# Second quarter's logits ahead of the last weighing, its ranks behind four packings, and a third kind of last tile

## The diff under test

Four edits. On TensorE logits(1) moves from behind the last project to ahead of the last weigh, and ranks_of(1) from behind 16 of the 32 packing steps to behind 4. On ScalarE route(1, 1), which serves those logits, moves up by three copies. On VectorE route(1) stands ahead of shares(3, ...). In the expert stage the rows are counted in units of 32 instead of 64; a last tile of up to 256 rows is of kind 1 as before, 257 to 288 is a new kind, 289 to 320 is the kind that took 257 to 320, and 321 and up is a full tile as before.

```diff
@@ -63,11 +63,11 @@
 XS = RING - CC
 MAX_COUNT = -(-N // T)
 MAX_TILES = (2 * N + E * (T - 1)) // T
-UNIT = 64
+UNIT = 32
 PER = T // UNIT
-PER_B = 10
+PER_B = 12
 PER_M = -(-(1 << PER_B) // PER)
-TAILS = ((2, 4 * UNIT), (3, 5 * UNIT))
+TAILS = ((2, 8 * UNIT), (3, 9 * UNIT), (3, 10 * UNIT))
 REGION = N + T + P
 PAD = T + P
 HIDE = 1e6
@@ -1071,8 +1071,8 @@
             one_hots(0)
             variance_of(2, 0)
             plan_rest()
+            route(1)
             shares(3, 3 * QT, NT)
-            route(1)
             spread_of(2, 0)
             then_who, k_who = names(0)
             spread(then_who, k_who)
@@ -1122,7 +1122,7 @@
             link(dve.tensor_scalar(plan_i[:, 1], plan_i[:, 0], UNIT.bit_length() - 1, None, ALU.logical_shift_right))
             link(dve.tensor_scalar(plan_f[:, 1], plan_i[:, 1], float(PER), None, ALU.max))
             link(dve.tensor_scalar(plan_i[:, 0], plan_f[:, 1], float(PER - 1), float(PER_M), ALU.add, ALU.mult))
-            dve.tensor_scalar(plan_i[:, 1], plan_f[:, 1], float(PER_M), None, ALU.mult)
+            dve.tensor_scalar(plan_i[:, 1], plan_f[:, 1], 1.0, float(PER_M), ALU.add, ALU.mult)
             link(dve.tensor_scalar(plan_i[:, 0], plan_i[:, 0], PER_B, None, ALU.logical_shift_right))
             link(dve.tensor_scalar(plan_i[:, 1], plan_i[:, 1], PER_B, None, ALU.logical_shift_right))
             link(dve.tensor_copy(plan_f[:, 2], plan_i[:, 0]))
@@ -1132,7 +1132,8 @@
             link(dve.tensor_copy(plan[:, 1], plan_f[0:1, 0]))
             link(dve.tensor_copy(plan[:, 3], plan_f[0:1, 3, E - 1:E].to_broadcast([1, E])))
             link(dve.scalar_tensor_tensor(plan_f[:, 4], plan_i[:, 1], -float(PER), plan_f[:, 1], ALU.mult, ALU.add))
-            link(dve.tensor_scalar(plan_f[:, 5], plan_f[:, 4], TAILS[0][1] / UNIT + 0.5, None, ALU.is_gt))
+            link(dve.tensor_scalar(plan_f[:, 5], plan_f[:, 4], TAILS[1][1] / UNIT + 0.5, None, ALU.is_gt))
+            link(dve.scalar_tensor_tensor(plan_f[:, 5], plan_f[:, 4], TAILS[0][1] / UNIT + 0.5, plan_f[:, 5], ALU.is_gt, ALU.add))
             link(dve.scalar_tensor_tensor(plan_f[:, 6], plan_f[:, 4], 0.5, plan_f[:, 5], ALU.is_gt, ALU.add))
             link(dve.scalar_tensor_tensor(plan_f[:, 7], plan_i[:, 1], 4.0, plan_f[:, 6], ALU.mult, ALU.add))
             link(dve.scalar_tensor_tensor(plan_f[:, 8], plan_f[:, 0], float(1 << PACK_B), plan_f[:, 7], ALU.mult, ALU.add))
@@ -1384,6 +1385,7 @@
                     ranks_of(0)
             project(NT - 2, NT)
             plan_products()
+            logits(1)
             weigh(NT - 1, GT - 1)
             project(NT - 1, NT)
 
@@ -1442,10 +1444,9 @@
                 pe.matmul(psR[:, 0, 0:E], tri[:], oh_p[:, 2].rearrange("p t e -> p (t e)"), start=True, stop=True)
                 pe.matmul(psR[:, 1, 0:E], ones[:], oh_p[:, 2].rearrange("p t e -> p (t e)"), start=True, stop=True).then_inc(rankp_ps[i], 1)
 
-            logits(1)
-            pack_part(0, 0, NT // 2)
+            pack_part(0, 0, NT // 8)
             ranks_of(1)
-            pack_part(0, NT // 2, NT)
+            pack_part(0, NT // 8, NT)
             logits(2)
             ranks_of(2)
             query_packed(0)
@@ -1660,6 +1661,7 @@
                 step(t, t % GT)
             act.wait_ge(z_ps, NT - 1)
             act.copy(z_all[:, NT - 2, :], psQ[:, C:2 * C]).then_inc(z_copied, 1)
+            route(1, 1)
             act.wait_ge(y_ps, NT + GT)
             act.copy(yT_sb[:].rearrange("p k c -> p (k c)"), psY[:, 0:C]).then_inc(y_used, 1)
             act.wait_ge(z_ps, NT)
@@ -1702,7 +1704,6 @@
                 wait_alone(act, lgp_ps[i], at)
                 act.copy(lg_p[:, 0, 0, :], psL[:, 0:E]).then_inc(lgp_ready[i], 1)
 
-            route(1, 1)
             root(2, 0)
             route(2, 0)
             query_packed(0)
```

## The program it belongs to

```python
def gnn(h, adjacency, Wq, Wk, Wv):            # h: (4096, 256)
    q, k, v = h @ Wq.T, h @ Wk.T, h @ Wv.T
    mask = adjacency.T                          # True with probability 0.000488
    scores = jnp.where(mask, q @ k.T, -1e30)
    attn = jnp.where(mask, jax.nn.softmax(scores, axis=1), 0.0)
    return attn @ v

def ffn(h, W_router, W1, b1, W2, b2):           # E 8, C 256, H 1024
    probs = jax.nn.softmax(h @ W_router, axis=-1)
    topk_p, topk_i = jax.lax.top_k(probs, 2)
    topk_p = topk_p / topk_p.sum(axis=-1, keepdims=True)
    combine = (jax.nn.one_hot(topk_i, 8) * topk_p[..., None]).sum(axis=1)
    out = 0
    for e in range(8):
        out = out + combine[:, e:e + 1] * (jax.nn.relu(h @ W1[e] + b1[e]) @ W2[e] + b2[e])
    return out

x = x + gnn(layernorm(x), adj, Wq, Wk, Wv)
x = x + ffn(layernorm(x), W_router, W1, b1, W2, b2)
```

## The kernel as it stood

| | |
|---|---|
| time, median of three runs | 804.13 us |
| the profiled execution's own time | 802.89 us |
| its span | 801.2 us |
| TensorE matmul busy | 670.7 us (84%) |
| VectorE busy | 548.6 us (68%) |
| ScalarE busy | 418.4 us (52%) |
| GpSimd busy | 422.9 us (53%) |
| mean granted TensorE clock | 0.903 |
| granted clock in tenths, 40 slices of 20 us | 9558999999999975565699999999999999999997 |

### Its profile

The page is one execution under the profiler, slowest core; times in us unless marked ns, Lnnn a source line. Parts: engine busy times, 40 slices in busy tenths (PEclk is TensorE's granted clock), DMA queues, the critical chain, the costliest instruction groups (busy, mean ns, idle before and its releaser), DMA issues.

```text
span 801.2 us, 19173 instructions
## 1 busy us (share of the span) xinstructions
PE 670.7 (84%) x5772; PEld 611.5 (76%) x5773; DVE 548.6 (68%) x1884; ACT 418.4 (52%) x1056; POOL 422.9 (53%) x452
## 2 busy tenths in 40 slices
PE   2439999999998890651699999999999999999994
PEld 1438888888887760541599999989989899999993
DVE  8827667878678879535675776767777776675553
ACT  2625665676766540331555465555655655555552
POOL 2077777777667748777214433444344434444334
PEclk9558999999999975565699999999999999999997
DMA  9991554355311312469524241333423433113111
GB/s 291 283 249 43 146 149 111 79 144 152 129 39 42 134 58 87 146 217 305 170 87 125 82 165 58 113 125 102 143 62 112 144 104 119 61 60 93 54 60 49
DMA packets 90102, 97.93 MB, mean 122 GB/s; under 512 B 10027, under 2 KB 79029, under 8 KB 89900
## 3 DMA queue, kind: packets, MB, share of 16 engines
q1 hardware_dynamic: 71548, 62.39, 26.0%
q0 software_dynamic: 18480, 34.66, 14.2%
HBM read 81.85 MB, written 31.13 MB: 141 GB/s over the span
## 4 chain that ended last, share of the span: by engine, by line
PE 74%; DVE 9%; ACT 6%; issue 4%; DMA 3%; POOL 2%; SPq 1%; POOLq 0%; DVEq 0%; ACTq 0%
PE psE L1509 16%; PE psY L1300 8%; PE psE L1511 8%; PE psH L1498 8%; PE psH L1499 8%; PE psH L1500 8%; PE psQ L1289 4%; PE psQ L1310 3%; PE codes L1263 2%; PE psT L1272 2%; PE psH L1482 2%; PE psL L1340 2%; ACT xT L1590 1%; DVE stats L676 1%; POOL expert_in L545 1%
## 5 line engine op out<-in xcount | busy, mean ns | idle before, releaser
L517 POOL DMA_INDIRECT nbr<-xn_rows,idx x160 | 164.2, 1026 | 90.8 <-issue 81.4
L1509 PE MATMUL psE<-w_parts,h_hi 128*128 128x512 f32 x552 | 202.6, 401 | 0.0
L1754 ACT ACTIVATE z_all<-psH,b1T 128x384 f32<-128x384 f32 x192 | 112.4, 585 | 162.8 <-PE psH L1500 162.8
L1203 DVE TENSOR_TENSOR h_lo<-z_all,h_hi 128x384 fp32r<-128x384 f32 x192 | 106.6, 558 | 95.6 <-ACT h_hi L1755 90.9
L1511 PE MATMUL psE<-w_parts,h_lo 128*128 128x256 f32 x552 | 154.7, 280 | 0.0
L601 POOL DMA_INDIRECT out<-y_out,tok_now x72 | 74.2, 1030 | 109.1 <-DVE y_out L1179 92.9
L1498 PE MATMUL psH<-x_hi,w_hi 128*128 128x384 f32 (+2 forms) x384 | 124.9, 325 | 4.1 <-DVE x_lo L1158 2.3
L1499 PE MATMUL psH<-x_lo,w_hi 128*128 128x384 f32 (+2 forms) x384 | 125.3, 326 | 0.0
L1500 PE MATMUL psH<-x_hi,w_lo 128*128 128x384 f32 (+2 forms) x384 | 124.8, 325 | 0.0
L1509 PEld LDWEIGHTS psE<-w_parts,h_hi 128*128 128x128 f32 x552 | 103.7, 188 | 19.2
L1755 ACT ACTIVATE h_hi<-psH,b1T 128x384 fp32r<-128x384 f32 x192 | 111.2, 579 | 0.0
(11 more groups left out here) (353 smaller groups left out, 1156.6 us busy)
## 6 DMA issues: line engine op xcount, KB each, us to landing
w_raw<-in_L_ffn_W SPq DMA_DIRECT2D x16, 1024.0 KB, 5.8
x_in<-expert_in SPq DMA_DIRECT2D x25, 390.0 KB, 4.0
adj_even<-in_adj SPq DMA_DIRECT2D x4, 2048.0 KB
late<-in_adj SPq DMA_DIRECT2D x4, 2048.0 KB
expert_in<-pad_row SPq DMA_DIRECT2D x8, 520.0 KB, 6.4
x_all<-in_x SPq DMA_DIRECT2D x4, 1024.0 KB, 8.9
xn_rows<-z_all SPq DMA_DIRECT2D x4, 1024.0 KB
out<-x_all SPq DMA_DIRECT2D x4, 1024.0 KB, 6.8
```

Source lines behind the costliest of these rows:

```text
L517: pool.indirect_dma_start(nbr[:, u * K + k, :], None, xn_rows, bass.IndirectOffsetOnAxis(ap=idx[:, u, k:k + 1], axis=0), bounds_check=ROW0 ...
L1203: dve.tensor_tensor(h_lo[:, hc, :], h_f[:, hc, :], h_hi[:, hc, :].bitcast(F32), ALU.subtract).then_inc(hl_ready, 1)
L1509: pe.matmul(psE[:, q, :], h_hi[:, hc, m], w2_parts[:, b, hc].rearrange("p s c -> p (s c)"), start=(hc == 0), stop=False)
L1754: act.activation(h_f[:, hc, :], psH[:, hc % RING, 0:T], ACT.Relu, bias=b1T[:, e * HC + hc:e * HC + hc + 1])
```

## A guess before measuring

GpSimd was taken to bound the kernel between about 270 and 380 us, TensorE from there. Gains of 2.5 + 1.5 - 0.4 = 3.6 us, minus a little for what hides, gave 800.9 us, range 798.4 to 803.5.

## On the chip

New time over old: 1.0562, so slower.

The changed kernel takes 849.04 us (846.66 to 851.03, four runs) against 803.35 us; the ratio is 1.0562, with an interval of 1.053 to 1.0594. That is 45.7 us more, where 800.9 us had been forecast.

What follows compares the result with a forecast made beforehand.

Steps and rivals of the forecast that it cites:

- An extra branch for eight experts: Expert stage: one more branch for each of eight experts was to cost perhaps 0.4 us.
- The shorter tails: Expert stage: two or three of five tails fit in 288 columns, at 0.6 us a tail, saving 1.5 us.
- The routing: Second quarter's positions come earlier, so GpSimd's scatter and whole series start 1.5 to 4 us earlier, 2.5 us likely.
- GpSimd's unbroken series: GpSimd's indirect transfers, 291.95 to 379.85 us with only issue gaps, were taken to hold up the first x_in tile.
- the GpSimd series would hide a later end of the packing: Routing: the packing's end and the names behind it may come 1 us later, at no cost.
- The clock during the delayed weighing: Routing on TensorE: ranks near 284.5 us at full clock, about 287 us if the clock falls there.
- The strongest way to the other side: Clock falls in weighing, ranks no earlier, packing ends 3 us later, no tail fits 288: 806.8 us; slower had 0.05.

## Review

### Why the prediction was wrong

The main cause: the loop over pairs of experts has eight bodies, each the code of one tile, in TensorE's program instead of six, and with that it is no longer kept between rounds but fetched again. The proof is the kernel before with two added bodies that never run: 843.88 us in one run against 804.99 us (19 runs between 800.3 and 806.17 us), with 28.1 us of issue waits where an expert begins and 66 packets on the instruction queue instead of 34. The same two bodies behind the loop cost nothing measurable (805.72 us in one run, 35 packets); one of them inside costs 31.4 us (835.67 us in one run against 804.31 us). So it is the loop's length that matters and not the program's. What runs adds a smaller part: with the new kinds in use and the old routing the kernel took 846.88 us, its waits 35.0 us in all against 28.1 us with bodies that never run.

Point by point:

- **An extra branch for eight experts at 0.4 us.** This is the step that failed. It priced the new kind as a branch and not as code in a loop. Measured alone, kinds and units took 846.88 us (ratio 1.0534, 1.0488 to 1.0579). No run isolates a branch without a body. The changed kernel took 45.7 us more; in the profiled executions its longer issue waits are 33 us (35.0 against 1.8 us), and the rest is mainly the clock. Over the expert stage the granted clock was 0.93 against 0.98, for it was at 0.50 for about 4 us behind the long waits, and the three groups of first products were busy 389.3 us against 375.0 us. The trace of before had a hint that was not read: the instruction queue brings nothing behind 510 us, where three of the loop's four rounds are still to be run or finished, so the loop was being kept. The runs show that what is kept has a limit.
- **The shorter tails, 1.5 us.** Mechanism right, size too small: four tails of five fit in 288 columns, not two or three, and each gains 0.76 us instead of 0.6 us, 3.0 us in all (seen in the kernel without the kind of 320 columns, where three of the four came through to the end of the span).
- **The routing, 2.5 us.** Wrong by a missed rival path. Alone it took 803.76 us, ratio 0.9996 (0.9975 to 1.0017). Its first half happened: the second quarter's positions came at 289.08 instead of 290.98 us. The prediction took GpSimd's unbroken series for the only bound. Beside it ran a chain on VectorE, from the end of the packing over the names (which token stands at which packed place) to the packed tokens' positions. The last operation on them began at 375.95 us and ended at 376.21 us, 1 us ahead of GpSimd, which took them up at 377.29 us. The later packing pushed that operation back to 376.43 us, and GpSimd then stood 2.40 us waiting for it and went on at 377.52 us, 0.86 us after its end. That the GpSimd series would hide a later end of the packing failed because that series was itself expected to end earlier.
- **The clock during the delayed weighing.** Seen rightly as a possibility: the weighing took 4.14 us with the routing alone, at a granted clock of 0.58, and 2.48 us at 1.00 before. TensorE ran the logits' small products ahead of it, and the clock was 0.50 over the last 4.6 us of them. The prediction gave the ranks about 287 us in that case, and they came at 286.76 us.
- **The strongest way to the other side, 806.8 us,** had a clock fall and no fitting tail, and knew nothing of the loop's size; 849.04 us lay far outside of it and of the range.

With the kind of 320 columns dropped, and all the rest of the change kept, the kernel took 804.27 us, ratio 1.0008 (0.9984 to 1.0032). So six bodies are as fast as before, but the gains that were forecast are not seen either. The routing alone gained nothing, and in the expert stage the tails' 2.3 us stand against 4.4 us lost once at the entry into the second expert and 1.2 us for the tail of 320 run as a full tile. That stage was 3.2 us longer in the profiled execution (418.8 against 415.6 us), which began it 3.0 us earlier than the one of before. Of these 3.0 us, 1.7 us were there ahead of all that the change moved, and why the other 1.25 us came here and not with the routing alone is open. Of the 4.4 us, 2.65 us are a wait, and behind it TensorE fell to its lower clock. That this comes from the first jump past both last-tile bodies is an inference from the place where it stands; no run isolated it.

### What to carry to other kernels

A specialized variant of a loop's body costs room in the loop whether it runs or not. Before one is added to a program with a long loop, look at the instruction queue of the profile over the later rounds: no packets there means that the loop is kept; packets there mean that each round fetches. How much room is left the view does not tell: here one body more was too much. And where an engine's unbroken series seems to bound a stretch, ask how early its last inputs were ready: here they were ready 1 us ahead, and since 0.86 us pass from ready to start, only about 0.2 us could have been gained by starting that series earlier.

### What the runs showed of the hardware

- TensorE repeats a loop without a fetch up to a size, and beyond it fetches nearly all in each round: 0, 24 and 28 packets from 510 to 850 us with six bodies, with one and with both added ones. With the two bodies behind the loop it was one packet. The time goes with it as a step: 804 to 806 us with six bodies in the loop, 836 us with seven, 844 us with eight. In the last round alone 8 packets of 16 KB came with seven bodies (715.9 us to the end) and 9 with eight (721.5 us to the end, bodies that never run). An estimate from these two counts: a body is about one packet, and the loop of six, which is kept, about seven. The Trainium skill, "Runtime: NRT & Kernel Launch", section "Instruction fetch mechanics", says that the instruction memory is a first-in, first-out store without a cache's benefit, with a window of two pages. These runs differ from that for TensorE: the loop of six bodies, by the estimate much longer than two packets, went through its later rounds with no packet at all, and the measurement decides. How much of the memory's size a loop may take was not measured more finely than one body.
- Returning to the start of a loop that isn't kept cost up to 11.9 us of waiting in one piece (at 606.70 us, with the kinds alone), and entering the second expert of a pair 3.7 to 4.0 us. The latter came only in the two rounds in which the pair's first expert ended with the shortest kind of last tile, 256 columns, so that TensorE jumped over the bodies of the others; that the jump is the reason is read from this order and was not tested. Where a wider last tile ran, in the first and the last round, there was none, and the returns behind a wider last tile were the shorter ones: 4.5 to 8.0 us against 11.1 to 11.9 us with both added bodies in the loop.
- A wait also costs afterwards: behind the 7.90 us wait, 384-column matmuls started 0.32 us apart instead of 0.17 us, at a granted clock of 0.50 from 508 to 512 us, against 1.00 from 499 to 500 us.
